# Three small copies of the fused stage move from VectorE to ScalarE in a two-layer graph network

**Profile.** The page is one execution under the profiler, slowest core; times in us unless marked ns, Lnnn a source line. Parts: engine busy times, 40 slices in busy tenths (PEclk is TensorE's granted clock), DMA queues, the critical chain, the costliest instruction groups (busy, mean ns, idle before and its releaser), DMA issues. The chain is left out here.

```text
span 5866.8 us, 87068 instructions
## 1 busy us (share of the span) xinstructions
PE 3991.2 (68%) x17113; PEld 3002.4 (51%) x17114; DVE 3479.5 (59%) x11262; ACT 1870.2 (32%) x5506; POOL 3562.7 (61%) x3618
## 2 busy tenths in 40 slices
PE   3888888888888888887884455555555555555555
PEld 2656565656565656565653344444444444444444
DVE  6677767776667777767674444444444444444444
ACT  2323232323232323232321333333333333333333
POOL 3666666666666666666663466666656666666664
PEclk8999999989998989999997677777777777777778
DMA  3555555555545455555452233333333333333332
GB/s 116 141 141 143 142 141 143 142 142 142 142 139 144 140 144 140 144 140 145 140 143 78 72 90 92 93 89 91 93 88 90 93 90 90 93 90 91 91 92 72
DMA packets 546631, 679.29 MB, mean 116 GB/s; under 512 B 341873, under 2 KB 379359, under 8 KB 546221
## 3 DMA queue, kind: packets, MB, share of 16 engines
q0 software_dynamic: 172416, 464.26, 27.5%
q1 hardware_dynamic: 359216, 201.09, 12.7%
q10 hardware_dynamic: 14976, 13.69, 0.7%
HBM read 648.41 MB, written 29.43 MB: 116 GB/s over the span
## 5 line engine op out<-in xcount | busy, mean ns | idle before, releaser
L752 POOL DMA_INDIRECT rows<-in_x,picked x1785 | 1823.7, 1022 | 1029.0 <-issue 442.8
L1660 POOL DMA_INDIRECT nbr<-nodetab,nbr_idx x1700 | 1610.4, 947 | 1039.3 <-issue 459.8
L783 PE MATMUL bank<-w_edge,feats 128*128 128x258 f32 x3264 | 1074.7, 422 | 361.0 <-issue 212.3
L798 PE MATMUL bank<-rows,hot 128*128 128x320 f32 x3570 | 1273.3, 457 | 10.8 <-issue 10.4
L1690 PE MATMUL bank<-nbr,w 128*128 128x258 f32 x3400 | 1051.5, 474 | 256.1 <-issue 146.0
L925 ACT COPY bank<-b_edge 128x258 f32<-128x258 f32 x1635 | 608.7, 377 | 1651.3 <-DVE unused L1153 1106.5
L1690 PEld LDWEIGHTS bank<-nbr,w 128*128 128x128 f32 x3400 | 808.4, 245 | 455.0 <-issue 173.3
L1722 ACT ACTIVATE w<-off,logit 128x128 f32<-128x128 bf16 x1700 | 523.6, 388 | 1526.5 <-DVE logit L1797 1341.0
L1153 DVE SCALAR_TENSOR_TENSOR unused<-bank,a_relu 128x258 bf16<-128x258 f32 x1632 | 685.2, 422 | 510.7 <-PE bank L783 270.8
L783 PEld LDWEIGHTS bank<-w_edge,feats 128*128 128x128 f32 x3264 | 604.0, 207 | 584.5 <-issue 291.8
L798 PEld LDWEIGHTS bank<-rows,hot 128*128 128x128 f32 x3570 | 724.2, 203 | 178.7 <-issue 37.0
(11 more groups left out here) (347 smaller groups left out, 3854.6 us busy)
## 6 DMA issues: line engine op xcount, KB each, us to landing
feats<-in_edge SPq DMA_DIRECT2D x408, 256.0 KB
rows<-in_edge SPq DMA_DIRECT2D x255, 128.0 KB
rows<-in_x,picked POOLq DMA_INDIRECT x1785
nbr<-nodetab,nbr_idx POOLq DMA_INDIRECT x1700
rows<-in_edge SPq DMA_DIRECT2D x153, 160.0 KB
nodetab<-tab ACTq DMA_DIRECT2D x52, 129.0 KB
x_blk<-in_x SPq DMA_DIRECT2D x52, 128.0 KB
x_rows<-u_n ACTq DMA_DIRECT2D x52, 128.0 KB
```

The costliest lines, as they stand in the source:

```text
L752: pool.indirect_dma_start(out=rows[:, STARTS[j] + s, 0:D], out_offset=None, in_=a["x"], in_offset=bass.IndirectOffsetOnAxis(ap=picked[j][: ...
L783: mm(y, feats[:, f0 * P:(f0 + 1) * P], w_edge[:], start=False, stop=True, skip_group_check=True).then_inc(o["y_ready"], 1)
L798: ins = mm(S_PS, hot[j % HR][:, s - STARTS[j], :], rows[:, s, :], start=(s == 0), stop=(s == SA - 1), skip_group_check=True)
L1660: pool.indirect_dma_start(out=nbr[:, TOFF[u] + k, :], out_offset=None, in_=nodetab, in_offset=bass.IndirectOffsetOnAxis(ap=nbr_idx[u][:, k ...
```

**Old kernel.**

- median of three runs: 5893.49 us (5886.27 to 5903.63)
- the profiled execution's own time: 5868.67 us
- its span: 5866.8 us
- PE busy: 3991.2 us (68%)
- DVE busy: 3479.5 us (59%)
- POOL busy: 3562.7 us (61%)
- ACT busy: 1870.2 us (32%)
- of 3000 us of the fused stage (150 to 3150): PE 2476.32, DVE 2106.95, POOL 1897.40, ACT 899.43 us busy, PEclk 0.92

**Reference program.**

```python
# layer 0
agg = segment_sum(concat([x[src], edge64], -1) @ W_message, dst)
h = layer_norm(relu(agg) + x)
x1 = norm(x + layer_norm(x + relu_mlp_skip(h, [W0, W1, W2], [b0, b1, b2])))
# layer 1: tgt = src, nbr = dst of the sorted edge list
h = lrelu(x1 @ w_W + w_b)
edge_h = lrelu(edge128 @ ew_W + ew_b)
e = concat([h[tgt], h[nbr], edge_h], -1) @ a_W + a_b
alpha = segment_softmax(e, tgt)
out = norm(x1 + lrelu(segment_sum(alpha * h[nbr], tgt)))
```

**Change tried.** Three copies that VectorE made in each pass are made by ScalarE: `base_cur` (the row base of the next block), `go` (whether the block's sums carry on) and the copy of `r_cur`, the 32 logits of a lane, into `r_all`. The first two move from VectorE's tile 22 to ScalarE's tile 20. The third moves from VectorE's `split_logits` to the end of ScalarE's pass, behind its tile 31 and ahead of the first seed of the next pass; it waits for the last logit. VectorE waits, before the first logit of the next pass, for the new semaphore `r_kept`.

```diff
                 # ScalarE
+                def base_of(p):
+                    if not isinstance(p, int):
+                        act.wait_ge(o["rel_ready"], p)
+                    s.copy(base_cur[:], base_go[:, bass.ds(p, 1), 0]).then_inc(o["base_ready"], 1)
+
+                def go_on(p):
+                    act.wait_ge(nx["s"], p + 1)
+                    s.copy(go[:], base_go[:, bass.ds(p, 1), 1]).then_inc(o["go_ready"], 1)
+
+                def keep_logits(p, e):
+                    act.wait_ge(o["logit_ready"], p * TILES + (TILES + LOG0))
+                    s.copy(r_all[:, bass.ds(e * TILES + TILES, TILES)], r_cur[:]).then_inc(o["r_kept"], 1)
...
+                        if kk == 20:
+                            base_of(p + 1)
+                            go_on(p)
...
                         if kk in node:
                             node[kk](p)
+                    keep_logits(p, e)
+
+                base_of(0)
+                act.sem_inc(o["r_kept"], 1)
...
                 # VectorE
-                def split_logits(w, at):
+                def split_logits(w):
                     wait_alone(dve, (o["logit_ready"], w * TILES + LOG0))
                     v.tensor_tensor(r_rest[:], r_cur[:], r_cur[:].bitcast(BF16)[:, 1::2], ALU.subtract).then_inc(o["parts_ready"], 1)
-                    v.tensor_copy(r_all[:, bass.ds(at, TILES)], r_cur[:])
                     v.tensor_copy(r_two[:, 0, :, :], upper(r_cur))
...
-                def base_of(p):
-                    v.tensor_copy(base_cur[:], base_go[:, bass.ds(p, 1), 0]).then_inc(o["base_ready"], 1)
-                def go_on(p):
-                    v.tensor_copy(go[:], base_go[:, bass.ds(p, 1), 1]).then_inc(o["go_ready"], 1)
...
                 def body(p):
                     for kk in range(TILES):
+                        if kk == 0:
+                            wait_alone(dve, (o["r_kept"], p + 1))
                         edge(p, kk)
...
-                        if kk == 22:
-                            base_of(p + 1)
-                            go_on(p)
...
-                    split_logits(p + 1, at + TILES)
+                    split_logits(p + 1)
...
-                base_of(0)
```

More of the change, by code:

```diff
@@ L673, in build @@
                 "slot_ready", "tagged_ready", "sorted", "rows_ready", "at_ready", "summed", "hot_ready",
-                "picked_ready", "tot_ready", "base_ready", "rel_ready", "go_ready", "keys_ready", "folded", "packed", "turned", "parts_ready", "seeded", "primed")}
+                "picked_ready", "tot_ready", "base_ready", "rel_ready", "go_ready", "keys_ready", "folded", "packed", "turned", "parts_ready", "seeded", "primed", "r_kept")}
             rows_out = sem("rows_out", ctx)
@@ L1329, in _ @@
                 dve.sem_inc(nx["s"], 1)
-                split_logits(0, 0)
+                split_logits(0)
                 n = count_of(dve)
```

**Predicted.** It took the loop of seed, edge matmul and logit as the bound, TensorE busiest; a seed 0.3 us later a pass, 15 us over 51 passes, 12 us kept, gave 5905 us, range 5880 to 5930.

**Effect.** Run time stayed within half a per cent, up by 0.41%.

| | before | changed |
|---|---|---|
| median of 42 runs each | 5885.92 us | 5908.81 us |
| range | 5859.49 to 5908.36 | 5880.98 to 5943.03 |
| the profiled execution's own time | 5868.67 us | 5924.95 us |

The ratio is 1.0041, with a 95% interval of 1.0031 to 1.0051: the changed kernel is slower by 22.9 us, or 0.45 us in each of the 51 passes. Single executions of one kernel lie up to 62 us apart. The profiled one is among the fastest of the kernel before and among the slower of the changed kernel: their spans differ by 54 us, of which 37 us lie between the first and the last `p_all` of the 51 passes and 17 us behind it, nearly all in the second stage, where nothing was changed. So the two profiles show what happens in a pass, and the sizes in us are taken from the medians.

The account below looks back on a forecast made before the run.

Parts of the forecast that it names:

- The mechanism it named: End of a pass: TensorE stands still 5.26 us until ScalarE's seed, which the moved logits copy would start 0.3 us later.
- VectorE's wait: Before VectorE's first logit of the next pass: the new wait is met by then; no cost was counted.
- The copy ahead of the seed: Between `p_all` and the seed: last logit's end, 0.1 us handover, about 0.18 us copy; seed 0.3 us later a pass.
- What of that delay reaches the end: Over 51 passes: of 15 us seed delay, part vanishes in TensorE's later waits in a pass; 12 us kept.
- The strongest way to end faster: VectorE's order of work paces the passes; three copies, 0.18 + 0.15 + 0.15 us, come off each: 24 us, 5869 us; faster 0.22.
- 2 us of slack at VectorE's tile 22: After the base copy (0.15 us) and carry flag, VectorE waits 2.00 us for its next logit, so removing them gains nothing.
- ScalarE's two copies at tile 20: Base and carry flag copies at ScalarE's tile 20 fall where it mostly waits and cost nothing.

**Why the prediction was right, and where its sum was not.**

Forecast were 5905 us, slower by 12 us; measured were 5908.81 us, slower by 22.9 us (1.0041, interval 1.0031 to 1.0051). The time lies in the range and the direction is right. That the time is only 4 us off is luck: the loss was 11 us larger than forecast, and the kernel before, taken at 5893.49 us from three runs, has a median of 5885.92 us over 42. The mechanism it named, a later seed for TensorE, is there in every pass, but by the other runs it carries only a part of the loss.

The main cause of the measured outcome is the move of the logits' copy: with only the two flags moved, the kernel took 0.9994 of its time before. That move adds two pieces to the boundary of a pass: a ScalarE copy ahead of the seed that TensorE waits for, and a VectorE wait right behind its jump back. With the seed taken ahead of the copy, 18 us of the loss stayed (5898.89 us, against 5880.88 us with the same seed and nothing moved); with the wait moved ahead of the jump as well, 7 us (5887.80 us), which is within the interval of no change. That the loss comes with these two pieces is shown; how it divides between them is argued, not shown.

- **VectorE's wait.** The prediction said that it is met by then, and priced it at nothing. This is the step that failed. It is met by then, but the kernel is slower with it: with only that wait added, on a count given long before, the kernel took 1.0028 [1.0006, 1.0050] of its time, though at a granted clock of 0.851 against 0.855; with the seed taken ahead of the copy the wait's move away from the pass top goes with 11 us, at an even clock. At a usual pass top the wait puts the first logit 0.16 us later (0.34 us in place of 0.18 behind the prefetch hint, a branch instruction of VectorE's jump back), 8 us over 51 passes. In passes in which VectorE's sequencer gets one instruction in about 0.7 us after the jump, each of the two instructions of the wait costs VectorE that much: the fourth logit is 4.48 to 5.10 us behind the hint in the four kernels with the wait there, and 4.13 to 4.33 us in the seven without. That these late passes make the loss is not shown.
- **The copy ahead of the seed.** Priced at 0.3 us a pass; it is 0.57 us (0.45 to 1.02 us from `p_all` to the seed, medians of 50 boundaries). The prediction counted the rest of the last logit, 0.1 us of handover and 0.18 us of copy. It left out the 0.23 us of issue between the copy and the seed, and the copy took 0.22 us. Read another way: the seed starts 0.45 us behind the start of the operation ahead of it in both kernels, `p_all` before and the copy after. The 0.57 us are the whole time by which the copy starts behind `p_all`, because its wait for the last logit holds back ScalarE's jump too, whose instructions ran beside `p_all` before.
- **What of that delay reaches the end.** The prediction kept 12 of 15 us. With a copy that nobody reads in the same place, a delay of 24 us cost 9 us (1.0017), and with six such copies 38 us cost 18 us (1.0031). As point values 0.4 to 0.5 comes through (the intervals leave 0.1 to 0.7), and 51 x 0.57 = 29 us make about 11 to 14 us, an estimate. By it two errors, a delay too short and a share too large, met at nearly the forecast 12 us, which is luck. The missing 9 to 12 us are what is left over for the wait, no measurement of it; 2.4 us of them lie outside the span of the profiled instructions, in this kernel and in the one with the flags alone moved.
- **The savings.** The strongest way to end faster gave back all three copies, 24 us. With the two flags alone moved, the kernel took 0.9994 [0.9975, 1.0013]: nothing to be had, as the prediction's 2 us of slack at VectorE's tile 22 said. ScalarE's two copies at tile 20 cost nothing measurable either, as predicted.
- **What stays open.** The exact split. The two orders of taking the parts away do not agree in time: with the wait moved and the seed left late, on another chip, the kernel stayed at 1.0049 [1.0026, 1.0072], while the wait alone cost 1.0028 on that same chip. Both ran there at a lower granted clock than the kernel before (0.849 and 0.851 against 0.855), and among that kernel's own executions 0.001 of clock goes with 3.7 us, which covers 22 of 27 us and 11 of 17.5 us. Whether the clock is lower because of the added pieces or the two only came together is the rival that no run settles; the changed kernel has 0.844 itself. The sizes 11 to 14 us for the seed and 9 to 18 us for the wait are estimates from the other runs. A second rival was not tried: register instructions that wait for nothing, added at the same place, would tell the wait from the mere shift of VectorE's instructions. Nor was it settled why instructions come so slowly in some stretches. The number of late passes (25 in the changed kernel's profile, 11 in the kernel before, 11 with the wait alone) is from one execution each and does not follow the time: with the seed late and the wait ahead of the jump there are 4, at a ratio of 1.0049.

The Trainium skill, "Runtime: NRT & Kernel Launch", Instruction fetch mechanics, says that the fetch of instructions is hidden in straight code and stalls behind a taken branch. The usual pass tops here agree, with 0.02 to 0.05 us for most register instructions; behind the jump, about one pass top in five of the kernel before is late by over 0.5 us. Straight code does not agree throughout: 59 of that kernel's 141 slow instructions stand 41 us or more behind the jump, with none taken between.

**What to carry to other kernels.**

A small operation moved to an idle engine is free only where nobody waits behind it: read which instruction follows it in that engine's order, and for whom that one is. Price the handshake as well as the work, and not only the copy's 0.22 us: a wait that is not yet met holds back everything behind it in the order, the loop's jump too, and even a met wait right behind the jump seems to cost (11 us back when it moved, not clear of the noise). A delay at one gate need not reach the end in full (here a third to a half, as point values): measure a dose of it. For a difference under 0.5%, set the granted clocks side by side before a cause is named.

**What the hardware showed.**

- In some stretches VectorE's register instructions, which usually take 23 to 190 ns, take about 700 ns each, one behind the other: in the kernel before 82 of them within 15 us of a jump back, which made 11 of 51 pass tops late by over 0.5 us, and 59 others 41 us or more behind it. The stretch shown of the changed kernel lasts about 6 us.
- ScalarE copies of 128x32 that depend on nothing start 0.12 us apart, though one takes 0.22 us: six took 0.81 us. Behind a single copy at the end of the pass the next pass's first operation starts 0.44 us after the copy's start, behind six 0.72 us after the first one's.
- The same kernel took 5800.74 us on one chip and 5885.66 and 5886.68 us on the others, 1.5% apart, more than three times what the change does; only runs of one chip can be compared. Its granted clock was 0.855 on the first and 0.846 and 0.847 on the others, and among its executions on one chip 0.001 less goes with 2.0 to 3.7 us more.
